# A vision tower on eight cores: the first input products of each FFN take centred tokens and are scaled behind PSUM

## The diff under test

Each FFN's `Norm` now gives only centred tokens first. In the split FFNs VectorE casts `XC` to a high part and subtracts for a low part, in two buffers that are free then. The first group of input products (the first two groups in f3) takes these right behind the variance products, in place of six filler products. A new VectorE instruction multiplies the group, on its way out of PSUM, by the reciprocal deviation, and Silu or Relu reads the result from SBUF. `XN` is written as before; the high part for all later groups is a cast of `XN` and no longer a scaling of `XC`. The router products come behind the first group (behind the second in f3). A semaphore of the tokeniser also gets a name of its own.

```diff
+        self.unscaled = 1 if self.split else 2
...
-                keep_clock(pe, 6)
+                keep_clock(pe, behind)
...
-                self.norm = Norm(src, XN, ready, w=f.width, hi=xs[0] if f.split else None)
+                self.norm = Norm(src, XN, ready, w=f.width)
...
-                if f.split and u + g == 0:
-                    return self.first_hidden(pe)
+                G = u * f.groups + g
+                if G < f.unscaled:
+                    x = self.first_x if f.split else [XC]
+                    if f.split:
+                        self.wait(pe, "xs", 2 * len(parts(w)))
+                    else:
+                        pe.wait_ge(sem("ln_cent"), self.norm.n + len(self.norm.parts) - 1)
+                else:
+                    x = xs if f.split else [XN]
+                    if f.split:
+                        self.wait(pe, "xs", 4 * len(parts(w)))
...
+            def first_scaled(self, dve, G):
+
+                w = self.f.width
+                self.wait(dve, "hps", G + 1)
+                dve.wait_ge(*self.norm.rooted())
+                dve.tensor_tensor(self.first_h[G], self.bank_pair(G), over(SQ[:, 1, 0:w], 2), ALU.mult).then_inc(self.sem("first_h"), 1)
...
             def tokens_dve(self, dve):
                 w = self.f.width
                 self.presets(dve)
-                self.norm.dve(dve)
-                if not self.f.split:
-                    return
-                for i, c in enumerate(parts(w)):
-                    dve.wait_ge(*self.norm.done(i))
-                    dve.tensor_tensor(xs[1][:, :, c], XN[:, :, c], xs[0][:, :, c].bitcast(f32), ALU.subtract).then_inc(self.sem("xs"), 1)
+                self.norm.centre(dve)
+                cut = list(enumerate(parts(w)))
+                if self.f.split:
+                    hi, lo = self.first_x
+                    for i, c in cut:
+                        dve.wait_ge(sem("ln_cent"), self.norm.n + i)
+                        dve.tensor_copy(hi[:, :, c], XC[:, :, c]).then_inc(self.sem("xs"), 1)
+                    for i, c in cut:
+                        self.wait(dve, "xs", i + 1)
+                        dve.tensor_tensor(lo[:, :, c], XC[:, :, c], hi[:, :, c].bitcast(f32), ALU.subtract).then_inc(self.sem("xs"), 1)
+                for i, c in cut:
+                    self.norm.scaled(dve, XN, i, c).then_inc(sem("ln_out"), 1)
+                if self.f.split:
+                    for i, c in cut:
+                        dve.wait_ge(*self.norm.done(i))
+                        dve.tensor_copy(xs[0][:, :, c], XN[:, :, c]).then_inc(self.sem("xs"), 1)
+                    for i, c in cut:
+                        self.wait(dve, "xs", 2 * len(cut) + i + 1)
+                        dve.tensor_tensor(xs[1][:, :, c], XN[:, :, c], xs[0][:, :, c].bitcast(f32), ALU.subtract).then_inc(self.sem("xs"), 1)
...
-                self.norm.pe(pe)
-                pe.wait_ge(*self.norm.high())
+                self.norm.pe(pe, behind=0)
...
                             self.hidden(pe, s, g).then_inc(self.sem("hps"), 1)
+                            if G == 0:
+                                self.logits_pe(pe)
...
-                            act.activation(self.sig[G % 2], self.bank(G, 0), ACT.Silu, bias=bias).then_inc(self.sem("sig"), 1)
+                            if G == 0:
+                                self.wait(act, "first_h", 1)
+                            x = self.first_h[0][:, 0, :] if G == 0 else self.bank(G, 0)
+                            act.activation(self.sig[G % 2], x, ACT.Silu, bias=bias).then_inc(self.sem("sig"), 1)
...
-                for _ in range({"f1": 5, "f2": 6}[self.p]):
+                for _ in range({"f1": 0, "f2": 2}[self.p]):
+                    next(route)
+                self.first_scaled(dve, 0)
+                for _ in range({"f1": 5, "f2": 4}[self.p]):
                     next(route)
...
-                        self.wait(pe, "sig", G + 1 - f.bank_slots)
+                        if G == f.bank_slots and G - f.bank_slots < f.unscaled:
+                            self.wait(pe, "first_h", 1)
+                        else:
+                            self.wait(pe, "sig", G + 1 - f.bank_slots)
                         self.hidden(pe, u, g).then_inc(self.sem("hps"), 1)
-                        if G == 0 and not f.split:
+                        if G == f.unscaled - 1:
                             self.logits_pe(pe)
...
                 if f.split:
-                    for _ in range(8):
+                    for _ in range(2):
+                        next(route)
+                for G in range(f.unscaled):
+                    self.first_scaled(dve, G)
+                if f.split:
+                    for _ in range(6):
                         next(route)
```

More of the change, by code:

```diff
@@ L216, in done, with rooted, pe @@
                 return sem("ln_out"), self.n + i % len(self.parts)
+            def rooted(self):
+                return sem("ln_rstd"), self.n + len(self.parts) - 1
             def high(self):
                 return sem("ln_hi"), self.first_high + len(self.parts) - 1
-            def pe(self, pe):
+            def pe(self, pe, behind=6):
                 for k in range(C):
@@ L351, in tok_cls @@
             dve.wait_ge(*tok_norm.done())
-            cls_column(dve).then_inc(sem("h0"), 1)
-        n0 = Norm(HT, XN, [(sem("h0"), 1)] * C, scale=1.0 + EPS, eps=1, gamma=vec("ln_gamma"))
+            cls_column(dve).then_inc(sem("tok_h"), 1)
+        n0 = Norm(HT, XN, [(sem("tok_h"), 5)] * C, scale=1.0 + EPS, eps=1, gamma=vec("ln_gamma"))
         ar = Arena(floor)
@@ L702, in total @@
                 every, plain, split = f.units * f.groups, not f.gated, f.split
-                return {"xs": len(parts(f.width)) * split, "wuhi": every * split, "wu": every * split, "wdhi": f.units * f.dn_parts * split, "wd": f.units * f.dn_parts * split,
+                return {"first_h": f.unscaled, "xs": 4 * len(parts(f.width)) * split, "wuhi": every * split, "wu": every * split, "wdhi": f.units * f.dn_parts * split, "wd": f.units * f.dn_parts * split,
                         "hps": every, "sig": every, "raw": every * f.gated, "raws": f.units * f.gated,
@@ L777, in hidden @@
                         if not f.split:
-                            mm = pe.matmul(self.bank(u * f.groups + g, i), raw("f3_up", u)[:, col:col + P], XN[:, k, 0:w], start=(k == 0), stop=(k == C - 1))
+                            mm = pe.matmul(self.bank(u * f.groups + g, i), raw("f3_up", u)[:, col:col + P], x[0][:, k, 0:w], start=(k == 0), stop=(k == C - 1))
                             continue
-                        mm = split3(pe, self.bank(u * f.groups + g, i), [x[:, col:col + P] for x in self.wu[u % self.slots]],
-                                    [x[:, k, 0:w] for x in xs], k == 0, k == C - 1)
-                return mm
[L786 to L798, removed]
+                        mm = split3(pe, self.bank(G, i), [m[:, col:col + P] for m in self.wu[u % self.slots]],
+                                    [v[:, k, 0:w] for v in x], k == 0, k == C - 1)
+                return mm
+            def first_scaled(self, dve, G):
[3 more added lines that the diff above has]
+                dve.tensor_tensor(self.first_h[G], self.bank_pair(G), over(SQ[:, 1, 0:w], 2), ALU.mult).then_inc(self.sem("first_h"), 1)
             def up_piece(self, x, g):
@@ L974, in place @@
                 late = ar.take(f"{p}rowsb", f.rows - cut, w)
+                if p == "f1":
+                    self.first_x, self.first_h = self.hid[2], [self.prod[-1]]
+                else:
+                    self.first_x = [ar.take(f"{p}first{x}", C, w, dtype=fr) for x in ("hi", "lo")]
+                    self.first_h = [ar.take(f"{p}firsth", 2, w)]
                 first, second = 1, 4
@@ L979, in bank, with bank_pair @@
                 return ps[:, (0, 2, 6)[G % 3] + i, 0:self.f.width]
+            def bank_pair(self, G):
+                b = (0, 2, 6)[G % 3]
+                return ps[:, b:b + 2, 0:self.f.width]
             def steps_range(self):
@@ L1079, in dve @@
                             self.wait(dve, "hid", s - len(self.prod) + 1)
-                            x, q = self.bank(G, 1), self.prod[s % len(self.prod)][:, g, :]
+                            x = self.first_h[0][:, 1, :] if G == 0 else self.bank(G, 1)
+                            q = self.prod[s % len(self.prod)][:, g, :]
                             if self.p == "f1":
@@ L1119, in place @@
                 self.scaled = [ar.take(f"{p}scaled{s}", C, w) for s in range(2)]
+                self.first_h = self.scaled[0:f.unscaled]
+                if f.split:
+                    self.first_x = [x[:, 0:C, :] for x in self.hid[1]]
                 if p == "f0":
@@ L1141, in pe @@
                 f, w = self.f, self.f.width
-                self.norm.pe(pe)
-                pe.wait_ge(*(self.norm.high() if f.split else self.norm.done()))
+                self.norm.pe(pe, behind=0)
```

(10 more changed lines are left out.)

## The program it belongs to

```python
def _layernorm(x, axis=-1, eps=1e-05):
    m = jnp.mean(x, axis=axis, keepdims=True)
    v = jnp.var(x, axis=axis, keepdims=True)
    return (x - m) / jnp.sqrt(v + eps)
...
h = h + _L0_ffn_ref(_layernorm(h, axis=-1), ...)   # f0: silu(x @ w1) @ w2, 8 experts, top 2, and a shared one
h = h + _L1_ffn_ref(_layernorm(h, axis=-1), ...)   # f1: (silu(x @ W1 + b1) * (x @ W3 + b3)) @ W2 + b2, 16 experts, top 4
h = h + _L2_ffn_ref(_layernorm(h, axis=-1), ...)   # f2: (silu(gate) * up) @ Wd, 32 + 8 experts, top 6
h = h + _L3_ffn_ref(_layernorm(h, axis=-1), ...)   # f3: relu(x @ w1 + b1) @ w2 + b2, 8 experts, top 1
```

## The kernel as it stood

| | |
|---|---|
| time, median of 3 runs | 623.32 us (623.27 to 624.05) |
| the profiled execution | 623.86 us |
| its span on the slowest core | 622.3 us (cores 616.4 to 622.3) |
| PE busy | 588.7 us (95% of the span) |
| DVE busy | 409.3 us (66%) |
| ACT busy | 309.0 us (50%) |
| POOL busy | 94.8 us (15%) |
| chain that ended last, PE's share | 79% |
| chain that ended last, DVE, "issue", ACT | 6%, 6%, 5% |
| granted TensorE clock, mean of the cores | 0.992 to 1.0 |

### Profiler output for the unedited kernel

The page is one execution under the profiler, slowest core; times in us unless marked ns, Lnnn a source line. Parts: engine busy times, 40 slices in busy tenths (PEclk is TensorE's granted clock), DMA queues, the critical chain, the costliest instruction groups (busy, mean ns, idle before and its releaser), DMA issues.

```text
span 622.3 us, 15769 instructions; the slowest of 8 cores (616.4 to 622.3 us)
## 1 busy us (share of the span) xinstructions
PE 588.7 (95%) x5301; PEld 546.7 (88%) x5301; DVE 409.3 (66%) x1016; ACT 309.0 (50%) x745; POOL 94.8 (15%) x119
## 2 busy tenths in 40 slices
PE   8799898999999899899999999999999899999998
PEld 7798887999999888789998864699998878989997
DVE  1677566988787467669988364489988376961101
ACT  2822224664564255547765235367655647714331
POOL 0122210025433000000000100000100065630100
PEclk9999799999999999999999999999999999999999
DMA  8714425296523025544972131027963100110970
GB/s 240 270 70 137 137 90 184 77 315 229 171 90 100 17 73 201 185 155 141 303 254 91 46 136 69 1 71 215 321 244 152 68 1 2 68 56 17 315 259 10
DMA packets 14299, 86.83 MB, mean 140 GB/s; under 512 B 1612, under 2 KB 2318, under 8 KB 6030
## 3 DMA queue, kind: packets, MB, share of 16 engines
q1 hardware_dynamic: 14222, 85.83, 41.1%
HBM read 85.62 MB, written 0.20 MB: 138 GB/s over the span
## 4 chain that ended last, share of the span: by engine, by line
PE 79%; DVE 6%; issue 6%; ACT 5%; DMA 2%; POOL 1%; DVEq 0%; ACTq 0%; SPq 0%; POOLq 0%
PE ps L289 34%; PE ps L778 5%; PE ps L1178 5%; PE ps L1896 4%; PE ps L189 4%; PE ps L428 3%; PE ps L1910 2%; PE ps L467 1%; DMA f2rowsa<-f_rows 1%; PE ps L1561 1%; PE ps L1351 1%; PE ps L406 1%; PE ps L1375 1%; PE ps L225 1%; PE ps L1341 1%
## 5 line engine op out<-in xcount | busy, mean ns | idle before, releaser
L189 PE MATMUL ps<-mean_sb 128*128 128x128 f32 x360 | 51.8, 287 | 4.1 <-DVE HT L1486 1.6
L189 PEld LDWEIGHTS ps<-mean_sb 128*128 128x128 f32 x360 | 46.7, 200 | 7.3 <-issue 7.1
L2064 DVE TENSOR_TENSOR_SCAN hb<-dA,h,ps 128x256 f32<-128x256 f32 x64 | 42.4, 724 | 8.6 <-ACT dA L1986 4.7
L1304 POOL TENSOR_TENSOR HT<-HT,f0scaled 128x516 f32<-128x516 f32 x8 | 32.3, 4040 | 85.1 <-DVE f0scaled L1237 85.1
L1203 ACT ACTIVATE f0raw<-ps 128x516 f32<-128x516 f32 x36 | 21.9, 608 | 37.7 <-PE ps L289 36.3
L1208 ACT ACTIVATE f3hid<-ps,vecs 128x130 f32<-128x130 f32 x64 | 20.1, 366 | 32.9 <-PE ps L778 32.9
L1896 PE MATMUL ps<-dg,dt 128*128 128x256 f32 x128 | 34.0, 392 | 1.8 <-DVE hb L2064 0.8
L1235 DVE SCALAR_TENSOR_TENSOR f3scaled<-ps,vecs,f3rows 128x130 f32<-128x130 f32 x14 | 4.3, 348 | 40.9 <-PE ps L1178 33.1
L778 PE MATMUL ps<-XN,ring 128*128 128x130 f32 x256 | 30.0, 275 | 0.3 <-DVE XN L254 0.3
L1178 PE MATMUL ps<-f3hid,ring 128*128 128x130 f32 x256 | 30.0, 274 | 0.0
L778 PEld LDWEIGHTS ps<-XN,ring 128*128 128x128 f32 x256 | 29.2, 190 | 0.5 <-issue 0.5
(11 more groups left out here) (774 smaller groups left out, 2072.5 us busy)
## 6 DMA issues: line engine op xcount, KB each, us to landing
ring<-in_w_f_up SPq DMA_DIRECT2D x33, 1024.0 KB, 6.6
ring<-in_w_f_dn SPq DMA_DIRECT2D x25, 1024.0 KB, 9.6
ring<-in_w_a SPq DMA_DIRECT2D x8, 706.0 KB, 17.0
ring<-in_w_a SPq DMA_DIRECT2D x8, 577.5 KB, 5.6
f2rowsb<-f_rows SPq DMA_DIRECT2D x1, 2193.0 KB, 19.3
f2rowsa<-f_rows SPq DMA_DIRECT2D x1, 1548.0 KB, 11.7
f1rowsb<-f_rows SPq DMA_DIRECT2D x1, 1032.0 KB, 12.7
ring<-in_w_a SPq DMA_DIRECT2D x1, 1024.0 KB, 15.4
```

The lines of the kernel that those rows point to most:

```text
L189: pe.matmul(ps[:, bank, 0:P], x, x, start=True, stop=True)
L1304: pool.tensor_tensor(self.h[:, :, 0:w], self.h[:, :, 0:w], self.scaled[u % 2], ALU.add).then_inc(self.sem("added"), 1)
L2064: ins = dve.tensor_tensor_scan(hb3[q % HB][:, i, :], dA3[q % DA][:, i, :], state_in(q)[:, i, :], h03[:, ct, n:n + 1], ALU.mult, ALU.add)
```

## On the chip

The kernel now needs 0.74% less time.

The kernel took 619.51 us (618.3 to 619.67, 4 runs) against 623.38 us before in the same comparison. The ratio is 0.9926, 95% interval 0.9909 to 0.9943: faster by 0.6 to 0.9%, a small difference but clear of the scatter. Of the kernels further down two had one run each in which the cores of one die ran at a lower clock (670 and 693 us); those two runs are left out of the times.

The account below looks back on a forecast made before the run. The prediction took TensorE, waiting at each FFN's start behind the variance, to stand on the way to the end. Gains of 0.8 + 0.9 + 1.1 + 1.4 = 4.2 us gave 619.2 us, range 617.6 to 621.5.

Parts of the forecast that it names:

- the four terms: Forecast gains of the first to the last FFN in order: 0.8, 0.9, 1.1 and 1.4 us, summing to 4.2 us.
- The last FFN: Two groups of products start behind the variance at 559.02 instead of 560.67 us, and TensorE never idles afterwards: 1.4 us gained.
- the modelled end of the variance row: In the last FFN, the variance products were taken to end at 559.02 us (558.33 + 0.69).
- a short wait for the bank: In the last FFN, a short PSUM bank wait, given no size, was allowed for in the 1.4 us gain.
- the deduction for VectorE: First two FFNs: 0.3 to 0.5 us taken off for added VectorE work, as its row of steps paces the start.
- the chain named: Split FFNs: router products, 1.2 us earlier in the third, bring forward route, Exp and table load, setting first Silu and bank reuse.
- mostly runs while ScalarE takes the Exp and loads the table: VectorE's added work, about 0.5 us of casts and a 0.69 us scaling from PSUM, mostly overlaps ScalarE's Exp and table load.
- The other side: VectorE paces the first three FFNs' starts, 1.2 us added delays each, only the last gains: about 625.5 us; slower given 0.05.

## Looking back

### Why the prediction held as a sum, and which of its terms were off

The kernel went from 623.38 to 619.51 us; 619.2 was forecast. The main cause is that at each FFN's start the next work waited behind the variance for Ln, Exp and a scaling, and the change brought it forward: the router products of the first three FFNs start about 1.15 us earlier behind the first variance product, and the first products of the last FFN 1.82 us. But what follows is not the same thing in the four FFNs, and the four terms (0.8, 0.9, 1.1 and 1.4 us, 4.2 together) measured 0.52, 1.47, 0.75 and 1.84 us (4.58 together), each as the FFN's stage, its time between fixed marks, a median over the cores. That the sum came so close is partly luck: the first and third terms were 0.63 us too high, the second and last 1.01 us too low, and 0.35 of the first FFN's 0.52 us has another source. Two slips of the forecast cost nothing: 623.32 less 4.2 is 619.1 and not 619.2, and of the third FFN's first group not half but eight of twelve products stood ahead of the router products.

**The last FFN (1.4 forecast, 1.84 measured): mechanism right, size low.** TensorE never idles after its first products, so all that starts earlier ends earlier. They start 1.82 us earlier behind the variance (0.52 instead of 2.34 us behind its first product). The forecast took 1.65 us from the modelled end of the variance row, as if nothing could start before it; in fact the next product starts 0.16 us ahead of that end. It also took off a short wait for the bank that did not come. With the change in this FFN alone the kernel took 620.87 us and the stage 62.06 us; with six fillers put back ahead of the first products the stage grew by 1.28 us.

**The second FFN (0.9 forecast, 1.47 measured): the step that failed is the deduction for VectorE.** The forecast took 0.3 to 0.5 us off because VectorE's row of steps would pace the start. TensorE paces it: it works through eight groups with hardly a wait, then transposes the routing weights, and the stage followed that transposition in every run: 1.56 us earlier with the change and the stage 1.47 shorter; 0.45 earlier and 0.48 shorter with the router products alone put first, 0.59 and 0.62 with the Silu table early as well, 0.69 and 0.63 in the changed kernel with its first Silu held back. Here the twelve products in the wait do pay, provided that the first Silu moves too. With both the stage took 80.07 us; with the Silu as early but no product moved 80.92 us; with the products moved but the Silu held back by 0.86 us 80.91 us. The change moved the Silu by 1.34 us, as the table load no longer stands behind the low products of the first group.

**The first and third FFN (0.8 and 1.1 forecast, 0.52 and 0.75 measured): the chain named was right, one price in it was missed.** The forecast said that router products, Exp and table load set the first Silu, and the Silu the reuse of the bank. So it was, one link further on: the fourth group's bank is freed in the first FFN by the second Silu, which follows the first, and in the third FFN by VectorE's product with the first Silu's result. Filler products of 1.50 and 1.05 us put into TensorE's wait for that bank changed these two stages by -0.04 and -0.15 us, within their scatter.

The failed step is that the new scaling "mostly runs while ScalarE takes the Exp and loads the table". It runs beside the Exp only, as VectorE issues it behind two steps of the routing, and the table load waits for its end, for it is placed right in front of the Silu and behind the Silu's wait: 0.45 us of idle ScalarE in the first FFN (102.42 - 101.98 us), 0.28 in the third. The Exp came 1.08 us earlier in both, the table load only 0.65 and 0.81 us. In the first FFN the 0.3 to 0.5 us that were taken off for VectorE's row of steps happen to be the size of this wait; in the third nothing was taken off. The Trainium skill, "ScalarE: Activation LUTs", section "Step-by-step: what each stage is for", says that the compiler places the load right before the activation that needs it; the loads shown from these runs stand so.

Moving the router products alone, with not one product put into the wait behind the variance, shortened the two stages by 0.73 and 0.52 us. Up to the first output products it gained 0.37 and 0.70 us, the whole change 0.50 and 0.71 us. So the order of work brought most of the gain there, and the twelve products moved gave TensorE mainly a longer wait (1.06 to 1.83 us, 0.25 to 1.10 us). With the load pulled ahead of the wait by a one-column Silu and the router products first, the first FFN's stage fell to 112.29 us, lower than the change brought it (113.13). The third stayed at 81.80 us: TensorE no longer waited for the Silu there, so an earlier Silu was worth nothing.

**Of the first FFN's 0.52 us, 0.35 came at its end and by no step of the forecast.** Its first output products start 0.50 us earlier. From there to the start of its last output products the stage takes 80.63 instead of 80.30 us, so only 0.17 us are left. On core 1 eight products at the start of groups of input products show as 0.30 to 0.31 us there instead of 0.28 us, where the kernel before had none; what releases these groups was not isolated. Behind the start of the last output products the stage takes 15.05 instead of 15.40 us, because VectorE's last scaling no longer starts 0.74 us behind the last product but 0.39 us. It is 15.05 us in every kernel whose first FFN was edited, also with the first Silu held back, and 15.40 us where the last FFN alone was changed. So it doesn't hang on the chain at the start, and its cause is open. The same 0.35 us are in the 0.73 us of the router products alone.

**The longer wait also met the clock.** In the profiled execution of the changed kernel one core of eight had a granted clock of 0.81 on average in the 9 us behind this wait in the first FFN, and its stage took 114.27 us, 1.1 us more than the others'. It was the slowest core, 617.8 us. With the same first FFN and fillers put back in the last one, three cores of eight took 114.15 to 114.23 us, and with the first Silu held back (TensorE's wait 2.35 us) again three, 114.74 to 114.92 us beside 113.85 to 113.94. No core did so in the kernel before (idle 1.06 us), nor where filler products filled the wait down to 0.52 us. These are counts from one execution of each kernel, and the seven other cores of the changed kernel kept the clock behind the same wait, so this is a sign and not a proof.

**The other side,** that the added 1.2 us on VectorE would delay the routing weights in the first three FFNs (625.5 us), did not come. The weights were copied 0.62, 1.67 and 0.77 us earlier behind the variance.

What stays open besides: ten small activations ahead of the Silu table moved the third FFN's Silu by 0.65 us and its stage by 0.87 us over the kernel before, 1.62 over the changed one. On seven cores TensorE's clock fell to the lower level behind a wait of 1.79 us, which made the transposition of the routing weights 2.08 us late; the eighth kept the clock and lost as much in later waits, one of them for routing weights that come through DRAM.

### What to carry to other kernels

Before moving work into a wait, ask what frees the next buffer. Where a chain through other engines frees it (here router products, Exp, table load, Silu), the moved work mostly lengthens the next wait, and the order of work in that chain brings most of the gain; where the engine itself is the queue, the work counts nearly one to one. Shortening one of the two helps only until the other is the longer one, as in the second and third FFN. A semaphore wait in front of an activation that needs another table also holds back the table load: put a tiny activation of that table ahead of the wait. Judge by stages between fixed marks in the trace of every core: 0.5 us shows there, and not in the time of the kernel. Then cut the stage once more, at its first and last output products, to see whether the gain lies where the change acts.

### What the runs showed of the hardware

The table load took 1.28 us each time, and the Silu started at most 0.02 us behind it (272.26 + 1.28 = 273.54, then 273.56). The Trainium skill, "ScalarE: Activation LUTs", section "What ACT_TABLE_LOAD costs", gives the same 1283 ns and 1380 ns of drain besides. The load agrees, the drain did not show here: from the start of the router's Exp (271.98) to that of the Silu were 1.58 us in all.

Ten one-column activations in a row took 1.02 us, 0.10 us each, though a single one shows as 0.20 us.

Single cores have a stage about 1 us longer in a run, and it is the clock. Core 6 of the changed kernel took 114.27 us for f0, the other seven 113.04 to 113.15 us. The windows of that stretch, core 6 and then core 5 (us, busy time and instructions of PE, PEld, DVE, ACT and POOL, granted clock, DMA share, GB/s):

```profile
106.00:115.00 9.00, 8.38 (x57) 8.35 (x58) 9.00 (x22) 7.87 (x16) 0.00 (x0) 0.81 0.00 1
```

```profile
106.00:115.00 9.00, 7.54 (x60) 7.24 (x61) 8.92 (x21) 8.39 (x18) 0.00 (x0) 1.00 0.00 1
```

Core 6 was granted 0.81 on average there, a part of the stretch at the lower of the two levels (1.2 for 2.4 GHz), core 5 the full clock. At the lower level a product of 258 columns shows as 0.42 us and the next one follows after 0.21 us, at the full clock as 0.28 and 0.12 us. TensorE had idled 1.86 us on core 6 and 1.88 us on core 5 before the stretch, so the length of the wait alone doesn't tell which core loses its clock. Which core has such a stretch changes from run to run, so a median over cores was used above.
